# Weighing the four parts of a batch in one burst, with seven probability tiles instead of four

### What is the reference?

```
q = _split_heads(x @ Wq.T + bq)
k = _split_heads(x @ Wk.T + bk)
v = _split_heads(x @ Wv.T + bv)
scores = jnp.einsum('hbnd,hbmd->hbnm', k, q) * SCALE
attn = jax.nn.softmax(scores, axis=-1)
out = jnp.einsum('hbnm,hbmd->hbnd', attn, v)
...
x = _layernorm(x + _L0_attn_ref(x, ...))
```

### Which lines change?

The four parts of batch c-1 are weighed in one burst in quarter 0 of turn c, behind the same first projection group behind which part 3 stood before. Quarters 1, 2 and 3 have no weighing any more. Since probabilities now live up to a turn longer, the ring `probs` has seven tiles instead of four, and the exponential k waits until tile k-7 has been used.

```diff
-        probs = ph.sb("probs", [T, 4, 4 * T], F32)
+        probs = ph.sb("probs", [T, 7, 4 * T], F32)
...
-                            wait(act, probs_used, k - 3)
-                            nc.scalar.activation(probs[:, k % 4], bank_score[e % 2][0:T, 0:4 * T], ACT.Exp,
+                            wait(act, probs_used, k - 6)
+                            nc.scalar.activation(probs[:, k % 7], bank_score[e % 2][0:T, 0:4 * T], ACT.Exp,
...
-                                                probs[:, k % 4, i * T:(i + 1) * T], start=True, stop=True)
+                                                probs[:, k % 7, i * T:(i + 1) * T], start=True, stop=True)
...
-                        b, part = (c, e - 1) if e else (c - 1, parts - 1)
-                        if on(b):
-                            weigh(b, part)
+                        if e == 0 and on(c - 1):
+                            for part in range(parts):
+                                weigh(c - 1, part)
```

### Where does the old version spend its time?

One profiled execution on the slowest core, in us unless ns is written; L12 is line 12 of the kernel. 1 busy time (PEld: TensorE's weight loads), 2 busy tenths in 40 slices (PEclk: granted clock), 3 DMA queues, 4 the chain that ended last, 5 costly groups with the idle time before them and its releaser, 6 DMA issues. The chain is left out here.

```text
span 1860.7 us, 46590 instructions
## 1 busy us (share of the span) xinstructions
PE 1629.8 (88%) x17724; PEld 1223.2 (66%) x17724; DVE 1153.1 (62%) x2648; ACT 915.8 (49%) x2168; POOL 747.5 (40%) x928
## 2 busy tenths in 40 slices
PE   4899999995999999999999998579999999999950
PEld 2666666663566666666665665368888888888840
DVE  5566666662888887788777888434444444444424
ACT  2344444443466666666666665434444444444423
POOL 6343343322755666765775576301111101111116
PEclk9999999997799999999999999779999999999985
DMA  6666666644444445555554453356555566666637
GB/s 174 186 188 172 177 187 176 181 112 97 136 139 138 131 125 145 145 140 136 147 166 124 132 150 98 127 199 238 224 220 222 223 228 237 238 238 228 220 88 184
DMA packets 204149, 317.11 MB, mean 170 GB/s; under 512 B 60600, under 2 KB 170840, under 8 KB 203928
## 3 DMA queue, kind: packets, MB, share of 16 engines
q1 hardware_dynamic: 188280, 247.16, 44.5%
q0 software_dynamic: 15648, 66.97, 10.2%
HBM read 225.84 MB, written 87.89 MB: 169 GB/s over the span
## 5 line engine op out<-in xcount | busy, mean ns | idle before, releaser
L1165 DVE TENSOR_REDUCE cross_mx<-cross_bank_max 112x2 f32<-112x750 f32 x512 | 460.7, 933 | 119.1 <-PE cross_bank_max L1245 116.4
L996 ACT ACTIVATE cross_probs<-cross_bank_score 125x448 f32<-125x448 f32 x768 | 406.5, 545 | 241.9 <-PE cross_bank_score L1235 238.9
L1556 PE MATMUL experts_bank_h<-experts_x_hi,w 128*128 128x256 f16 x2240 | 373.3, 274 | 1.4 <-DVE experts_x_lo L1477 1.4
L1556 PE MATMUL experts_bank_h<-experts_x_lo,w 128*128 128x256 f16 x1120 | 306.6, 274 | 0.0
L1514 DVE TENSOR_TENSOR experts_hid<-experts_bank_h,experts_gated 128x256 f32<-128x256 f32 x280 | 118.6, 424 | 285.5 <-ACT experts_gated L1453 285.4
L1235 PE MATMUL cross_bank_score<-cqst,ckst 97*125 97x448 f16 x768 | 283.9, 371 | 4.8 <-ACT cross_probs L996 2.4
L1245 PE MATMUL cross_bank_max<-ckst,cqst 96*112 96x375 f16 x1024 | 258.8, 335 | 28.2 <-DVE cross_mx L1165 21.2
L1427 POOL DMA_INDIRECT y<-experts_y,experts_dest_i x70 | 67.2, 960 | 510.1 <-ACT experts_y L1465 499.4
L1556 PEld LDWEIGHTS experts_bank_h<-experts_x_hi,w 128*128 128x128 f16 x2240 | 220.0, 98 | 27.7 <-DVE experts_x_lo L1477 1.8
L1261 PE MATMUL cross_bank_out<-cross_probs,cross_val 125*32 125x112 f32 x6144 | 202.0, 264 | 0.1
L1453 ACT ACTIVATE experts_gated<-experts_bank_h 128x256 f32<-128x256 f32 x280 | 107.5, 384 | 189.9 <-PE experts_bank_h L1556 185.5
(11 more groups left out here) (216 smaller groups left out, 2746.9 us busy)
## 6 DMA issues: line engine op xcount, KB each, us to landing
w<-w_halves SPq DMA_DIRECT2D x35, 3072.0 KB, 11.7
cross_ew<-in_experts POOLq DMA_DIRECT2D x32, 768.0 KB, 5.5
w_halves<-cross_ew_half POOLq DMA_DIRECT2D x32, 768.0 KB
ckst<-cross_k SPq DMA_DIRECT2D x96, 187.5 KB
cross_v<-front_v SPq DMA_DIRECT2D x24, 531.2 KB
cross_val<-cross_v SPq DMA_DIRECT2D x32, 398.4 KB
front_src<-in_ctx_t SPq DMA_DIRECT2D x24, 500.0 KB, 8.9
experts_rows<-routed SPq DMA_DIRECT2D x35, 260.0 KB, 6.3
```

The lines of the kernel that those rows point to most:

```text
L996: nc.scalar.activation(probs[:, e % PROBS], bank_score[e % 2][0:SC, 0:4 * T], ACT.Exp, scale=CROSS_SCALE).then_inc(probs_ready, 1)
L1165: nc.vector.tensor_reduce(mx[:, b % nb, 2 * n:2 * n + 2], bank_max[n % 2][0:T, :, 0:S], AX.X, ALU.max).then_inc(max_read, 1)
L1556: last = nc.tensor.matmul(bank_h[f % 4][:, mat * BLOCK:(mat + 1) * BLOCK], w13(p, wh, mat, k, f), xt[:, p, k], start=n == 0, stop=n == len ...
```

### How fast was the old version?

| what | value |
|---|---|
| median of three runs | 1861.12 us (1859.83 to 1864.59) |
| the profiled execution's own time | 1862.62 us |
| its span in the trace | 1860.7 us |
| mean granted clock of TensorE | 0.954 |
| TensorE busy, whole span | 1629.8 us, 88% |
| VectorE, ScalarE, GpSimd busy | 62%, 49%, 40% |
| `front`, first to last matmul | 19.2 to 450.2 us |

### What happened to the run time?

The edit saved 1.1% of the run time.

The changed kernel took 1842.57 us in the median (1841.48 to 1843.59) against 1862.42 for the kernel before on the same chip: a ratio of 0.9894, 95% interval 0.9877 to 0.9911, 19.8 us less. A second measurement beside other kernels gave 0.9905 (0.9868 to 0.9942). The forecast was 1848, 13.5 us less, with a range of 1840 to 1855. The sign, the place and the mechanism were right; the size was 6 us short of the first measurement and 4 us short of the second, whose ratio stands for 17.7 us. Both lie above the 10 to 17 us that the prediction gave its own sum.

The account below looks back on a forecast made before the run. TensorE was taken to set the self-attention stage's pace. In us, 9.5 (pc turns) + 4.2 (px turns) + 0.6 + 1.4 + 1.3 - 2.9 (transfers) - 0.6 = 13.5 less, giving 1848, range 1840 to 1855.

Parts of the forecast that it names:

- own sum: Whole kernel: the prediction's terms add to 13.5 us less; 10 to 17 us less had a chance of 0.57.
- Step 1: TensorE's path: three lone weighing groups at 0.42 us become burst groups at 0.19, 0.70 us shorter per turn.
- Step 2: pc turn: ScalarE's chain limits q_hi's gain to 0.11 us, so a turn saves 0.53, 9.5 us over 18.
- The prediction's own sign: VectorE's hold on the late projection group (L595 for L516): if it stays 0.57 us, the sum rises by 3 us.
- Step 3: px turn: ScalarE does not hold q_hi, so the turn saves the full 0.70 us, 4.2 us over six turns.
- Step 5: Row of negated maxima: late transfers make three turns behind px items give back 0.95 us each, 2.9 us.
- Step 6: Start and end: turns 0 and 1 gain 0.6 us, 2 and 3 1.4, 28 to 31 1.3; last batch loses 0.6.
- Rival A: TensorE's path alone decides, 0.70 us saved in every turn: 22.4 us less, 1839 us; chance 0.12.
- Rival C: Each group in the burst keeps its 0.33 us: only 2 us less in all, 1859 us; chance 0.06.
- rule of the Trainium skill on signals: Burst: completion increments serialise at 26 ns each, 0.08 us per burst, 2.5 us over 32 batches; no extra price expected.

Follow-up runs that it names:

- late-but-not-adjacent kernel: Changed kernel with all four parts weighed in quarter 0 but a score, a maximum and a projection group between them: 1862.12 us, 1.0019 of before.
- two bursts: Kernel weighing parts 0 and 1 together in quarter 2, parts 2 and 3 in the next turn's quarter 0, instead of one burst: 1846.32 us, 0.9938 of before.
- doubled groups: Changed kernel with each part's four matmuls issued twice, one signal per part as before: 1861.88 us, 1.0030 of the kernel before.
- extra instruction: One more ScalarE instruction a turn, in both kernels: pc turns 11.59 us instead of 11.10 in the changed kernel, 11.96 instead of 11.82 in the one before.
- second profile: The changed kernel measured again, nothing altered: 1844.91 us, 0.9905 of the kernel before.
- ring alone: Kernel before with seven probability tiles and nothing else changed: 1860.74 us, 0.9995 of before.
- copy-first: Changed kernel with VectorE reading quarter 2's first projection group before q_lo, not after: 1838.73 us, 0.9899 of the kernel before.

### Why was the prediction right in kind and short in size?

- Step 1, TensorE's own path. Right: 0.91 us for the burst (forecast 0.90 to 0.91), 0.19 for a group in it, and a change of width as the thing that costs, all shown by the late-but-not-adjacent kernel, the two bursts and the doubled groups. It is not float32 that costs: the float32 transposes of the turn step start 0.21 us after a 500-column matmul (238.88 to 239.09), that matmul's usual distance. Nor is it few columns alone: row0, with 16 columns of output, takes 0.10 us between two wide steps and delays neither. What about the weighing matmuls sets the price, 32 columns placed in quarters or something else, no run separates. One term was left out: whatever stands behind a weighing takes 0.04 to 0.06 us longer (a score too, 0.23 to 0.24 instead of 0.19 to 0.20). Heads takes 0.20 us to the query instead of 0.25, and the turn step 0.19 instead of 0.25. With three such places the path gets 0.85 us shorter, and a px turn shows it: 13.33 to 12.48. The forecast had 0.70.
- Step 2, ScalarE's chain in a pc turn. The mechanism is shown by the extra instruction. Its size was off: the chain had 0.35 us and not 0.22. q_hi starts 6.88 into the turn and not 6.98, since heads_t follows the turn step by 2.27 and not 2.32, and q_hi follows heads_t by 0.24 where the sum had left 0.30. So the late projection group starts 0.24 earlier (8.68 to 8.44) and not 0.11, and with 0.48 behind it (forecast 0.42) the turn saves 0.72 and not 0.53. Over 18 turns this is 3.4 us, the largest mis-sized term. The prediction's own sign for this had come: the wait of L595 stayed near 0.57 (0.53), and "the sum rises by 3 us".
- Step 3, a px turn, saved 0.85 and not 0.70 by the term left out of step 1: 0.9 us over six turns.
- Step 5, what the transfers take back. This is the term that failed: 2.9 us were forecast. The excess of the six turns concerned over a plain pc turn is 1.48 us after (1.72 in the second profile) and 1.39 before (1.20 with the ring alone), so 0.1 us, or about half a microsecond at most. I had taken the chain from the px turn's q_lo to the row's landing as fixed. It is not. On the mean of the six cycles the row was issued 14.6 us after the px turn's row0 before, and 13.7 after. Of this, 0.48 is the advance of q_lo, behind whose stores in the queue the last store for the nine loads is issued; that much the forecast allows. The rest is the chain behind it. From that last store to the nine loads it took 4.5 us before in the two cycles that TensorE waited for, among them, and 2.6 to 3.0 in the other four; after, 2.6 to 2.7 in all six. Why the 4.5 us did not come again no run settles, and with it the cause of this miss stays partly open. The count was misread too: of the three waits beside the first in the earlier trace rows, which average 0.7 us, one of 1.28 lies in turn 2, and turns 4 to 27 had two, of 0.38 and 0.51. That the transfers do take the gain back once turns fall to 10.4 us is shown by copy-first: 10.5 us more of wait.
- Step 6. Turns 28 to the end gave 1.5 us (0.7 forecast). The start, for which 2.0 us were forecast, lost 1.5 us from the first row0 to the fifth in the first profile, with the low clock, and gained 1.0 in the second (43.62 us before, 45.09 and 42.60 after).
- Rival A, 1839, was nearer than my own sum to the first measurement, and a little further from the second (22.4 and 13.5 us against 19.8 and 17.7). The pc turn of 11.1 us was its sign as well. But its reason is not the one shown: TensorE's own path did not decide every turn, ScalarE's chain cost 0.13 in each pc turn; the path was just shorter than both of us had it. Rival C is refuted by the burst of 0.91 us and the doubled groups. The sum of what the steady turns did is 17.2 us; the forecast for them was 9.5 + 4.2 - 2.9 = 10.8.
- The rule of the Trainium skill on signals ("TensorE: Matmul & The Clock Gate", section "The cost: per-tile semaphore tail") would have added 0.08 us to a burst. The trace does not agree: the burst took 0.91 us with four signals, and 0.33 + 3 x 0.19 = 0.90, with the 0.19 taken from the doubled groups, which bring no signal. So at most 0.01 us is to be seen here, where the signals are spread over the 0.91 us of the burst.

### What carries over to other kernels?

Group matmuls that use 32 output columns: each time TensorE goes from wide matmuls to these and back costs 0.23 us here, and 0.05 on the step behind, and it hides in a profile as short "issue" waits and as a busy engine. Compare start times with the pitch of the columns to see it. Before moving work away from an engine that is the bound, read how much room the second chain has with the instruction-to-instruction distance, not with the idle time printed in a row. And when two edits each take half a microsecond out of a turn, measure them together: here 0.7% and 1.1% alone gave 1.0% together, since the wait for a transfer then set the turns.

### What was not expected of the hardware?

- A wait of TensorE for a transfer can cost more than its own length: behind waits of 2.8 to 4.4 us the granted clock was 0.64 and 0.50 for several microseconds, and matmuls of 500 columns started every 0.42 us instead of 0.21. Shorter waits did it as well: 2.14 us in copy-first (0.53) and 2.05 in the same order without the burst (0.61). It is not certain to happen: after waits of 3.1 and 3.4 us in two profiles of the same kernel it was 0.50 once and 1.00 once.
- A 3.5 KB transfer behind 1956 KB in the same queue was read 6.4 us after its issue, long after the last issue ahead of it had ended. That is little more than before (5.8 and 6.0 us where TensorE waited for it). What counted was when it was issued: putting 612 KB behind it and not between the nine loads and it was worth 18 us in the whole kernel, the lower clock behind the waits included.
- The cross stage, whose code never changed, took 701.5 to 711.9 us in thirteen profiles, and turn 0 two microseconds more or less with the clock. Runs of the kernel before differ by 13 us (1855 to 1868), so these two can be most of it. Why they vary stays open.
